# A routed two-layer kernel: new order of the first layer's pairs, second norm on ACT, new order of shared products and counts

## The edit

Four things change. (1) The first layer's pairs are ordered anew on PE, ACT and DVE: the turn and up product of pair `i`, the turn of the hidden rows of pair `i-1` and the down product of pair `i-2` stand in one period, in another order, and there are more warm-up products before and fewer between. (2) Pool computes only a shift for the second norm, and ACT applies it; the turned rows of the second layer go to the bank `acc` and no longer to `ht_bank`. (3) Pool takes the second norm between other pieces of weight work, and all six adding transfers stand behind the last norm and the last `weights_lo`; ACT negates behind the pairs, among the parks. (4) One shared up product stands ahead of the early count, four before the early numbering, one and three around the late count, and the last three behind the late numbering, which now stands behind PE's waits for `sums_in` and `experts_ready`.

```diff
-WARM_UPS = (4, 4, 22)
-FILLERS = 3
+WARM_UPS = (4, 4, 28)
+FILLERS = {0: (2, 2), 1: (2, 0)}
...
-NEGATED_AT = {8: 0, 9: 1, 10: 2, 11: 3, 12: 4}
...
# Pool, norm_2
                 for t in range(a, b):
-                    pool.tensor_scalar(hn[:, t, :], xt[:, t, :], mv[:, 1, t, 0:1], rstd[:, 1, t:t + 1],
-                                       ALU.subtract, ALU.mult).then_inc(normed[1], 1)
+                    pool.tensor_scalar(shift[:, 1, t:t + 1], mv[:, 1, t, 0:1], rstd[:, 1, t:t + 1], -1.0,
+                                       ALU.mult, ALU.mult).then_inc(shifts[1], 1)
...
# Pool, order
             weights_cast(CAST + 1)
-            for b in range(2, SUMMED):
-                weights_lo(b)
-                weights_cast(CAST + b)
+            weights_cast(CAST + 2)
             norm_2(0)
-            for b in range(CAST + SUMMED, BLOCKS):
-                weights_cast(b)
+            weights_lo(2)
+            weights_cast(CAST + 3)
+            weights_cast(CAST + 4)
+            norm_2(1)
+            weights_lo(3)
+            norm_2(2)
+            weights_cast(CAST + 5)
+            weights_cast(CAST + 6)
             pool.memset(hid_s[:, :, IB:FB * P], 0.0).then_inc(hid_zero, 1)
-            norm_2(1)
-            norm_2(2)
-            for b in range(SUMMED, SUMMED + 3):
-                weights_sum(b)
             norm_2(3)
-            for b in range(SUMMED + 3, BLOCKS):
+            weights_lo(4)
+            for b in range(SUMMED, BLOCKS):
                 weights_sum(b)
...
# ACT
+            def apply_2(t):
+                act.wait_ge(shifts[1], t + 1)
+                act.activation(hn[:, t, :], xt[:, t, :], ACT.Identity, bias=shift[:, 1, t:t + 1],
+                               scale=rstd[:, 1, t:t + 1]).then_inc(normed[1], 1)
...
             for i in range(PAIRS + 2):
-                if i + 2 < PAIRS:
-                    apply_a(i + 2)
-                if 1 <= i < PAIRS:
-                    silu_a(i)
-                if i + 2 < PAIRS:
-                    ht_high(i + 2)
+                if 1 <= i < PAIRS + 1:
+                    silu_a(i - 1)
+                if i < PAIRS:
+                    ht_high(i)
+                if i + 1 < PAIRS:
+                    apply_a(i + 1)
                 if 1 <= i < PAIRS + 1:
                     hidta_high(i - 1)
-                for m in range(LAST - 1):
+                for m in range(LAST):
                     if i == 2 * m + 9:
                         h2_high(m)
-                if i in NEGATED_AT:
-                    negate(SUMMED + NEGATED_AT[i])
-            for b in range(SUMMED + len(NEGATED_AT), BLOCKS):
+                    if i == 2 * m + 8:
+                        apply_2(2 * m)
+                        apply_2(2 * m + 1)
+            h2_high(LAST - 1)
+            negate(SUMMED)
+            negate(SUMMED + 1)
+            apply_2(NT - 2)
+            apply_2(NT - 1)
+            park(0)
+            h2_high(LAST)
+            for b in range(SUMMED + 2, BLOCKS):
                 negate(b)
-            h2_high(LAST - 1)
-            h2_high(LAST)
-            for n in range(STEPS):
+                park(b - SUMMED - 1)
+            exponents(0, EARLY, 0)
+            for n in range(BLOCKS - SUMMED - 1, STEPS):
                 park(n)
...
# DVE
             for i in range(PAIRS + 2):
-                if 1 <= i < PAIRS:
-                    hidden_a(i)
-                if i + 2 < PAIRS:
-                    ht_low(i + 2)
...
-                if 1 <= i < PAIRS + 1:
-                    hidta_low(i - 1)
-                for m in range(LAST - 1):
-                    if i == 2 * m + 9:
-                        h2_low(m)
-                if i >= 2:
-                    add_result(i - 2)
+                if 1 <= i < PAIRS + 1:
+                    hidden_a(i - 1)
+                if i + 1 < NT:
+                    norm_shift(i + 1)
+                if i < PAIRS:
+                    ht_low(i)
+                for m in range(LAST - 1):
+                    if i == 2 * m + 10:
+                        h2_low(m)
+                if i >= 2:
+                    add_result(i - 2)
+                if i + 3 < NT:
+                    norm_stats(0, i + 3)
+                if 1 <= i < PAIRS + 1:
+                    hidta_low(i - 1)
                 if i >= EA + 1:
                     norm_stats(1, i - EA - 1)
             h2_low(LAST - 1)
             choose(0, EARLY)
-            h2_low(LAST)
             early_places()
             number_slots(0, EARLY)
+            h2_low(LAST)
             number_rows(0, FIRST, 0)
...
             number_slots(EARLY, NT)
+            number_rows(FIRST, TILES, 1)
             slot_split(0)
-            number_rows(FIRST, TILES, 1)
...
# PE
             for i in range(PAIRS + 2):
-                if 1 <= i < PAIRS:
-                    up_a(i)
-                if i + 2 < PAIRS:
-                    turn_ht(i + 2)
+                if i < PAIRS:
+                    turn_ht(i)
+                if i in FILLERS:
+                    warm_up(FILLERS[i][0])
+                if i >= 2:
+                    down_a(i - 2)
+                for m in range(LAST - 1):
+                    if i == 2 * m + 9:
+                        turn_2(m)
                 if 1 <= i < PAIRS + 1:
                     turn_hid(i - 1)
-                if i < FILLERS:
-                    warm_up(3)
-                if i >= 2:
-                    down_a(i - 2)
-                for m in range(LAST):
-                    if i == 2 * m + 8:
-                        turn_2(m)
-                    if i == 2 * m + 10:
-                        gate(m)
+                if i == PAIRS:
+                    gate(0)
+                if i == 0:
+                    pe.wait_ge(c_los, EA)
+                if i < PAIRS:
+                    up_a(i)
+                if i in FILLERS:
+                    warm_up(FILLERS[i][1])
+            turn_2(LAST - 1)
+            gate(1)
             gate(LAST - 1)
+            up(0)
             turn_2(LAST)
-            up(0)
-            up(1)
-            gate(LAST)
             count(0, EARLY, 0)
-            for n in range(2, 7):
+            for n in range(1, 5):
                 up(n)
             number(0, EARLY, 0)
-            for n in range(7, 10):
-                up(n)
+            gate(LAST)
+            up(5)
             count(EARLY, NT, 1)
-            for n in range(10, STEPS):
+            for n in range(6, 9):
                 up(n)
             pe.wait_ge(experts_ready, 1)
             pe.wait_ge(w_los, SUMMED)
             pe.wait_ge(sums_in, 16 * (BLOCKS - SUMMED))
...
             for i in range(2):
                 hold_expert(i)
+            number(EARLY, NT, 1)
+            for n in range(9, STEPS):
+                up(n)
             slot_turn(0)
-            number(EARLY, NT, 1)
             slot_turn(1)
```

More of the change, by code:

```diff
@@ L201, in build @@
         passed = f32(c_hi[0:1, 0, 0:3 * EB * (TILES - FIRST)]).rearrange("p (i h e) -> p i h e", h=3, e=EB)
-        halves = [w_flat[:, 2 * TG * k:2 * TG * k + 2 * TG] for k in range(TOP * NT * D // (2 * TG))]
-        halves += [f32(c_hi[:, e, :]) for e in range(1, EA)] + [last_half[:, :]]
+        halves = [f32(c_hi[:, e, :]) for e in range(1, EA)] + [last_half[:, :]]
+        IN_RING = len(halves)
+        halves += [w_flat[:, 2 * TG * k:2 * TG * k + 2 * TG] for k in range(TOP * NT * D // (2 * TG))]
         z = [f32(c_lo[:, q, :]) for q in range(GROUPS)]
@@ L487, in h2_high @@
                 act.activation(h2_hi[:, :, TG * m:TG * m + TG],
-                               ht_bank[:, :].rearrange("p (k n) -> p k n", k=KD), ACT.Copy).then_inc(h2_his, 1)
+                               acc[:, :].rearrange("p (k n) -> p k n", k=KD), ACT.Copy).then_inc(h2_his, 1)
             def park(n):
@@ L492, in park @@
                 if n == 0:
+                    act.wait_ge(resid, PAIRS)
+                if n == IN_RING:
                     act.wait_ge(w_los, SUMMED)
-                    act.wait_ge(resid, PAIRS)
                 act.activation(halves[n][:, 0:TG], up_of("shared", n)[:, 0:TG], ACT.Silu)
@@ L523, in _ @@
             apply_a(0)
[L524 to L527, removed]
             for i in range(PAIRS + 2):
-                if i + 2 < PAIRS:
-                    apply_a(i + 2)
-                if 1 <= i < PAIRS:
-                    silu_a(i)
-                if i + 2 < PAIRS:
-                    ht_high(i + 2)
+                if 1 <= i < PAIRS + 1:
[4 more added lines that the diff above has]
+                    apply_a(i + 1)
                 if 1 <= i < PAIRS + 1:
                     hidta_high(i - 1)
-                for m in range(LAST - 1):
+                for m in range(LAST):
                     if i == 2 * m + 9:
                         h2_high(m)
-                if i in NEGATED_AT:
-                    negate(SUMMED + NEGATED_AT[i])
-            for b in range(SUMMED + len(NEGATED_AT), BLOCKS):
+                    if i == 2 * m + 8:
```

(18 more changed lines are left out.)

## What the kernel has to compute

```python
x = x + layer_0(layernorm(x), ids, ctx, ctx, ctx)
x = x + layer_1(layernorm(x), gate_w, w1, w2, w3, sw1, sw2, sw3)

def layer_0(h, token_ids, Wg, Wu, Wd):        # Wg = Wu = Wd = ctx, 4 x 256 x 256
    expert_ids = minimum(token_ids // 3125, 3)
    for e in range(4):
        y = (silu(h @ Wg[e].T) * (h @ Wu[e].T)) @ Wd[e].T
        out = where(expert_ids == e, y, out)

def layer_1(x, gate_w, w1, w2, w3, sw1, sw2, sw3):   # 8 experts of 176, a shared one of 352
    scores = softmax(x @ gate_w.T)
    top_w, top_idx = top_k(scores, 2)
    for e in range(8):
        y = y + dense_w[:, e] * ((silu(x @ w1[e].T) * (x @ w3[e].T)) @ w2[e].T)
    z = silu(x @ sw1.T) * (x @ sw3.T) @ sw2.T
    return y + z
```

## The kernel as it stood

| what | before |
|---|---|
| median time | 161.54 us |
| profiled execution | 161.37 us |
| its span | 159.6 us |
| mean granted TensorE clock | 0.889 |
| PE busy | 122.9 us (77%) |
| DVE busy | 105.4 us (66%) |
| POOL busy | 101.0 us (63%) |
| ACT busy | 78.2 us (49%) |
| chain of waits, PE | 49% of the span |
| chain of waits, POOL | 25% of the span |

### One profiled run, no edit

One profiled execution on the slowest core, in us unless ns is written; L12 is line 12 of the kernel. 1 busy time (PEld: TensorE's weight loads), 2 busy tenths in 40 slices (PEclk: granted clock), 3 DMA queues, 4 the chain that ended last, 5 costly groups with the idle time before them and its releaser, 6 DMA issues.

```text
span 159.6 us, 3279 instructions
## 1 busy us (share of the span) xinstructions
PE 122.9 (77%) x874; PEld 108.8 (68%) x874; DVE 105.4 (66%) x401; ACT 78.2 (49%) x203; POOL 101.0 (63%) x111
## 2 busy tenths in 40 slices
PE   4996596996796559999877999999999998710000
PEld 1432485995795459999866999999999998610000
DVE  1796767799477360765789975949949489458500
ACT  4574654777469112344435847747567465400000
POOL 1068889999949990005647777777778244577630
PEclk9999779999779556999999999999999999965555
DMA  4973247775590999993313333333342110383610
GB/s 151 371 310 88 77 119 240 215 239 186 138 308 0 170 206 216 223 211 83 109 59 98 103 103 101 89 112 91 106 96 101 63 38 9 104 276 103 241 66 0
DMA packets 9968, 22.42 MB, mean 141 GB/s; under 512 B 2046, under 2 KB 5374, under 8 KB 9952
## 3 DMA queue, kind: packets, MB, share of 16 engines
q0 software_dynamic: 4848, 15.31, 36.5%
q1 hardware_dynamic: 4400, 6.36, 11.9%
q10 hardware_dynamic: 704, 0.55, 1.1%
HBM read 18.02 MB, written 5.11 MB: 145 GB/s over the span
## 4 chain that ended last, share of the span: by engine, by line
PE 49%; POOL 25%; DVE 8%; DMA 7%; issue 5%; DVEq 1%; POOLq 1%; ACT 1%; ACTq 0%
POOL hn L352 5%; PE up L1227 5%; POOL xt L336 4%; PE up L1231 4%; PE up L1228 4%; POOL rstd L341 4%; POOL we_lo L366 4%; PE up L1125 3%; POOL ws_lo L366 3%; PE up L1127 3%; PE up L1131 3%; DMA w_raw<-result_rows 3%; DMA result_rows<-hm,result_row 2%; PE logits L1213 2%; PE acc L1146 2%
## 5 line engine op out<-in xcount | busy, mean ns | idle before, releaser
L383 POOL DMA_INDIRECT hn<-rows,source_row x23 | 22.8, 989 | 21.7 <-DVE source_row L815 15.3
L389 POOL DMA_INDIRECT result_rows<-hm,result_row x18 | 18.5, 1026 | 9.5 <-ACT hm L573 5.1
L1227 PE MATMUL up<-we_hi,ht_hi 128*128 x46 | 15.4, 336 | 0.0
L1228 PE MATMUL up<-we_lo,ht_hi 128*128 x46 | 14.8, 323 | 0.0
L1000 PE MATMUL acc<-ones_b 128*128 128x512 bf16 x39 | 13.8, 511 | 1.1 <-POOL power L332 1.1
L939 DVE TENSOR_TENSOR w_raw<-up,sg_a 128x176 f32<-128x176 f32 x23 | 7.8, 337 | 10.3 <-ACT sg_a L561 10.2
L1125 PE MATMUL up<-h_hi,ws_hi 128*128 128x256 f32 x48 | 13.8, 308 | 0.0
L336 POOL DMA_INDIRECT xt<-x,nat x8 | 8.0, 1006 | 9.1 <-DVE nat L631 7.5
L1127 PE MATMUL up<-h_hi,ws_lo 128*128 128x256 f32 x48 | 13.3, 298 | 0.0
L561 ACT ACTIVATE sg_a<-up 128x176 f32<-128x176 f32 x23 | 7.3, 318 | 10.2 <-PE up L1231 10.2
L1231 PE MATMUL up<-we_hi,ht_lo 128*128 x46 | 11.2, 324 | 0.0
(11 more groups left out here) (209 smaller groups left out, 445.9 us busy)
## 6 DMA issues: line engine op xcount, KB each, us to landing
we_hi<-w_expert POOLq DMA_DIRECT2D x7, 608.0 KB, 4.2
we_lo<-w_expert POOLq DMA_DIRECT2D x6, 608.0 KB, 12.7
w_raw<-result_rows SPq DMA_DIRECT2D x4, 384.0 KB, 4.6
w_raw<-w_expert SPq DMA_DIRECT2D x2, 608.0 KB, 5.5
w_raw<-w_shared SPq DMA_DIRECT2D x3, 384.0 KB, 6.0
hn<-ctx_t SPq DMA_DIRECT2D x4, 256.0 KB, 4.1
rows<-hn SPq DMA_DIRECT2D x4, 256.0 KB, 2.8
hn<-rows,source_row POOLq DMA_INDIRECT x23, 2.9
```

Of the source, the lines that this page charges most:

```text
L383: pool.indirect_dma_start(slot_in[:, i % SLOT_INS, :], None, rows2, bass.IndirectOffsetOnAxis(source_row[:, i:i + 1].bitcast(U32), 0)).the ...
L389: pool.indirect_dma_start(result_rows, bass.IndirectOffsetOnAxis(result_row[:, i:i + 1].bitcast(U32), 0), slot_out[i % SLOT_OUTS], None, b ...
L1227: pe.matmul(dst, rows_hi, w(we_hi, k), start=(k == 0), stop=False)
L1228: pe.matmul(dst, rows_hi, w(we_lo, k), start=False, stop=False)
```

## A guess before measuring

The six adding transfers bind, landing near 72 us; three ups of 2.1 to 3.8 us put slot 0's copy at 76 to 76.5. 79.7 minus 76.2 is 3.5; 161.5 minus 3.5 gives 158.0 us, range 155.3 to 161.0.

## Measured

Run time went up by 3.2%.

The changed kernel takes 166.18 us (median of 4 runs, 165.74 to 166.62) against 161.33 us for the kernel before (median of 4 runs): ratio 1.0319, 95% interval 1.0268 to 1.037. It is slower by 3%.

The account below looks back on a forecast made before the run.

Parts of the forecast that it names:

- what binds: Ahead of slot 0, the six adding transfers bind; PE waits for them before the late numbering and three up products.
- the larger term: when PE goes on: PE's wait for the six adding transfers: first issued near 51.5 to 52 us, the last landing near 72 us.
- 51.5 to 52 and 20: Adding transfers: first issue near 51.5 to 52 us, then some 20 us of transfer, as read from the kernel before.
- the smaller term: the price of an up: Three ups after PE's wait: 1.28 us each at 1.2 GHz, 0.71 at 2.4; together 2.1 to 3.8 us.
- The slower case that it named: Pairs in a serial ACT, DVE, PE round: 2.7 us each, landing 77, slot 0 at 81, 163 us; slower 0.09.

## Review

### Why the prediction was wrong

The prediction said 158.0 us, faster by 2%; the kernel takes 166.18 us, 3% slower than before.

**The main cause.** The change puts the late numbering and the last three shared up products on PE behind its wait for the six adding transfers, which write the low parts of six experts' weights. PE idled 7.03 us there, to 77.18 us, and then needed 6.16 us for work that it could have done in the idle time. With only these calls moved back ahead of the wait the kernel took 159.7 us, 6.5 us less and 0.7% faster than before. With only this order put into the kernel before, that took 165.98 us, 5.1 us more; there the wait that ended last was for DVE's late numbering, and the ups stood behind that. Each way the order is enough to make the measured loss.

**Right: what binds.** The prediction named the transfers as the wait that ends last, said that PE would idle and come out of it at the low clock, and saw the three ups behind it. All of this is in the trace. It saw the mechanism and still forecast a gain, because two terms of its sum were too small. Slot 0 was copied at 84.08 us and not at 76.2. Of these 7.9 us, 5.2 are in when PE goes on and 2.7 in what it then does; 158.0 plus 7.9 is 165.9 us, and the profiled execution took 165.74.

**Wrong, the larger term: when PE goes on.** It took 72 us for the end of the wait; PE went on at 77.18, 5.2 us later. Three things make this up (they add to 5.5, as 51.5 to 52 and 20 give a little less than the 72).

- The first transfer was issued at 53.63 us and not at 51.5 to 52, about 1.9 us late. The last statistics were ready at 49.2 us and not at 47: the ten pairs behind the first took 2.58 us each on average (25.8 us from the first addition to the last) and not 2.2.
- From first issue to last landing the six took 21.9 us and not 20. The 20 came from a misreading of the kernel before: it took the fall of the mean DMA share, at about 72 us, for the last landing. The last transfer landed there at 75.0 us, 23.9 us after the first issue. The landing hangs on the DMA engines' work more than on the last issue: when four negations were made early and the last transfer was issued 5 us sooner, the longest of the six took 18.0 us to land and not 12.3, and slot 0 came no earlier.
- Then 1.69 us pass between the landing and PE's next product, in which PE reads two expert numbers into registers. The sum had left this out. It is 1.7 us again in the kernel with the ups ahead of the wait.

**Wrong, the smaller term: the price of an up.** The prediction took 0.71 us for an up at 2.4 GHz and 1.28 us at 1.2, and so 2.1 to 3.8 us for three. One up is twelve products, two halves of six, and these are the prices of one half. ACT's parks before the change stand 1.41 us apart, one for each up, which says it plainly. The three took 6.0 us here, partly at the low level, and 4.2 us at the high one in the kernel without transfers. The sum holds some 3.5 us for them (76.2 less 72, less 0.75 us from the turn of slot 0 to its copy); with the measured 6.16 us of numbering and ups it would have come to about 160.7 us, hardly a gain.

**The slower case that it named.** The prediction's own strongest way to a slower kernel let pairs of 2.7 us put the landing at 77 us. The pairs took 2.58 us, the landing came at 75.48, and its price of 163 us again had ups at half of what they cost.

**Where the gain went.** The pairs ended 2.9 us earlier. Without the six transfers, with the new order kept, the kernel took 156.18 us. So the stages ahead of the transfers do gain. But the transfers begin 2.5 us later than before, since all six now stand behind the last norm and the last low part on Pool, and the last lands at 75.5 us, where it landed at 75.0 before. That landing was hidden before, since PE was busy with ups until 78.97 us; now it is what slot 0 waits for. With the transfers ahead of that low part the last landed at about 74.1 us, but the kernel took 161.16 us, since ACT's fifth park and, behind a DVE instruction of 3.58 us, the late count were held up to the end of the low part. With the first norm's shift one period earlier the last addition stayed where it was (47.89 against 47.92 us); what bounds the pairs stays open.

### What to carry to other kernels

On an engine that runs in order, work placed behind a wait is paid in full after the wait when that wait ends last, and here also at a lower clock, 0.69 on average after 7.03 us of idling; work whose inputs are there before the wait ends belongs ahead of it. Register loads behind such a wait are paid too, 1.7 us here; moving them ahead of it was not run. When a change shortens one stage, find the wait that will end last in its place, and look at when it ends in the kernel before, even if it is hidden there. Take that from the landing of the last transfer and not from the mean DMA share, which in the kernel before had fallen some 2.5 us earlier. Count the products in a unit of work before pricing it: the group of rows that repeats may be only half of it.

### What the runs showed that I had not expected

- Adding transfers move bytes slowly at a full DMA share. In the kernel after, the stretch 60 to 64 us has a share of 1.04 and 203 GB/s, with transfers that add; 50 to 52 us, with casting loads of weights under way, has 1.07 and 350 GB/s:

```profile
50.00:52.00 2.00, 1.67 (x8) 1.67 (x9) 0.28 (x1) 2.00 (x3) 1.90 (x4) 0.60 1.07 350
...
60.00:64.00 4.00, 3.72 (x42) 3.46 (x40) 3.74 (x20) 3.98 (x10) 2.12 (x3) 1.00 1.04 203
```

- After 2.56 us of idling ahead of slot 0, two turning products took 0.66 us and not 0.38, in the kernel with the ups ahead of the waits; its span from slot 0 to the end was 81.2 us, where the kernel before has 80.6. In the kernel with the negations ahead of the parks the same two products took 0.41 us after 2.70 us of idling, at a granted clock of 1.00 in the stretch 77 to 78 us. So the length of this one idle time does not tell the level.
- A DVE instruction on 40 numbers took 3.58 us instead of 0.18 when it stood beside Pool's low part of 3.10 us. In the kernel before, beside the low part at 33.66 us, a DVE product of 128 by 256 numbers kept its 0.41 us, so not every instruction is held.
